# First expert tiles loaded inside the attention stages, shared expert's weights loaded and split inside the routed stage, constants issued from another queue

## The chip, the cores and the metric

The kernel runs on one core of a Trainium2 chip. The metric is the device time of one execution in microseconds (us); the time given is the median of several executions.

## The reference

Two transformer layers over 32 sequences of 256 tokens (8192 tokens, 128 features, f32). Each layer normalises, adds an attention and a mixture of experts to `x`; both branches read the same normalised `xn`.

```python
xn = _layernorm(x)                       # layer 0
x = x + _L0_attn_ref(xn, ...)            # 16 heads of 8, causal
      + _L0_ffn_ref(xn, ...)             # 8 experts, top 2, gelu, 128 -> 512 -> 128
xn = _layernorm(x)                       # layer 1
x = x + _L1_attn_ref(xn, ...)            # one head of 128
      + _L1_ffn_ref(xn, ...)             # one shared expert for all tokens, and 7 routed ones, top 2;
                                         # each silu(x @ gate) * (x @ up) @ down
```

## The kernel before

Each stage is a block in which the five engines run their own instruction lists and meet at a barrier at its end. The stages follow one another: `norm_and_route` of layer 0, `causal_attention`, `expert_tiles` "experts0" (71 tiles), `norm_and_route` of layer 1, `attention`, `expert_tiles` "experts1" (70 tiles), and `expert_tiles` "shared" (32 tiles, the shared expert over all tokens, which also adds the routed rows and writes the output).

During each attention stage GpSimd (POOL) scatters every token's row twice into the DRAM tensor `rows_in`, sorted by expert (`scatter`, L829), so that a routed stage can work in tiles of 256 rows of one expert. Which expert and which rows a tile has is read from SBUF tables into registers of SyncE (SP).

In a routed stage SP's `load(tile)` (L552 to L558) reads the row number, issues the load of the tile's tokens (`tok`, L556, 132 KB), reads the expert, and issues the load of its weights (`pack`, L558, 578 KB in experts0, 768 KB in experts1). There are six buffers (`UNROLL`). The first six loads are issued when the stage begins, the third and later ones each after the tile two places earlier has landed; from the seventh on SP waits until the result of the tile that held the buffer has been taken (`y_kept`).

For each tile TensorE (PE) turns the tokens (`turn`, L588), and VectorE (DVE) splits them into a high and a low half (`split_x`, L701 and L703). The first weights are split likewise: ScalarE (ACT) makes `w_high` (L658), DVE makes `w_low` (L709). Then PE does `hidden` (L612: 12 matmuls in experts0, 24 in experts1), ACT the function, and PE `down` (L623). PE's order is written out: turn(0), turn(1), hidden(0), and then for each tile i: turn(i+1), hidden(i), down(i-1). An engine works its list in order, so hidden(0) stands behind turn(1). POOL sends each result to its rows with indirect DMAs (L802) and at the end of the stage waits for all of them.

The shared stage has one pack. SP loads it when the stage begins (L561), ACT and DVE split it, and DVE then splits the first two tiles of `xnT`, which is in SBUF already. POOL fetches the routed rows (`fetch`, L808).

A stage's starting semaphore values (`START`) are raised by the engines themselves as their first act in it: SP's first load waits for `y_kept`, which DVE raises, and POOL's first fetch for `added`, which DVE raises.

In the first block SP issues the loads of the constants and of the two gates (L1512), and in the next one the eight loads of x.

Of the kernel before, what the change touches and what calls it, by code (L numbers as in the profile page):

```python
# [8 lines left out]
F32 = mybir.dt.float32  # L9
F32R = mybir.dt.float32r  # L10
# [5 lines left out]
P = 128  # L16
# [12 lines left out]
TOP = 2  # L29
# [428 lines left out]

class Tile:
# [42 lines left out]
def expert_tiles(nc, layer, tiles, const, packs, gated, routed, rows_in, rows_out, routing, tag=0, x=None,  # L502
                 xnT=None, out=None):
# [10 lines left out]
    with ExitStack() as ctx:  # L514
# [3 lines left out]
        pack = [sb(f"pack{i}", [P, W]) for i in range(UNROLL if routed else 1)]  # L518
        tok = [sb(f"tok{i}", [P, S, ROW]) for i in range(UNROLL)] if routed else None

        UP = (2 if gated else 1) * HID
        w_high, w_low = ([sb(f"{n}{i}", [P, UP], F32R) for i in range(2 if routed else 1)] for n in ("w_high", "w_low"))
# [17 lines left out]
        tile_in = [sem(f"tile_in{i}") for i in range(UNROLL if routed else 1)]  # L540
# [9 lines left out]
        @block.sync  # L550
        def _(sp):
            def load(tile):  # L552
                i, j = tile.i, tile.place
                sp.wait_ge(y_kept, START + i - (UNROLL - 1))
                r = sp.value_load(routing.row_of_tile[0:1, bass.ds(i, 1)], min_val=0, max_val=rows_in.shape[0] - FT)
                sp.dma_start(tok[j][:], rows_in[bass.ds(r, FT), :].rearrange("(s p) d -> p s d", p=P)).then_inc(tile_in[j], 16)  # L556
                e = sp.value_load(routing.expert_of_tile[0:1, bass.ds(i, 1)], min_val=0, max_val=packs.shape[0] - 1)
                sp.dma_start(pack[j][:], packs[bass.ds(e, 1), :, :].rearrange("e p w -> (e p) w")).then_inc(tile_in[j], 16)  # L558

            if not routed:  # L560
                sp.dma_start(pack[0][:], packs[0, :, :]).then_inc(tile_in[0], 16)  # L561
                sp.wait_ge(tile_in[0], 16)

                def write(tile):
                    sp.wait_ge(added, START + tile.i + 1)
                    sp.dma_start(out[bass.ds(tile.i * FT, FT), :].rearrange("(s p) d -> p s d", p=P),
                                 x[:, bass.ds(S * tile.i, S), :]).then_inc(written, 16)

                over_tiles(sp, 0, tiles, write)
                sp.wait_ge(written, 16 * tiles)  # L570
                return
            for semaphore in tile_in:
                sp.sem_inc(semaphore, START)
            for i in range(UNROLL):
                if i > 1:
                    sp.wait_ge(tile_in[i - 2], Tile(0, i - 2).loaded())
                load(Tile(0, i))
            over_tiles(sp, UNROLL, tiles, load)

        @block.tensor  # L580
        def _(pe):
# [9 lines left out]
            def hidden(tile):  # L591
# [5 lines left out]
                pe.wait_ge(w_ready, i + 1 if routed else 1)  # L597
# [33 lines left out]
            if not routed:  # L631
                pe.wait_ge(tile_in[0], 16)
# [16 lines left out]
        def _(act):  # L649
            def split_w(tile):  # L650

                i, j = tile.i, tile.place
                if routed:
                    act.wait_ge(tile_in[j], tile.loaded())
                    act.wait_ge(hid_ready, START + PER_TILE * (i - 1))
                else:
                    act.wait_ge(tile_in[0], 16)
# [21 lines left out]
            split_w(Tile(0, 0))  # L679
            if routed:  # L680
# [3 lines left out]

                split_w(Tile(0, 1))
# [7 lines left out]
        def _(dve):  # L693
# [86 lines left out]
            if not routed:  # L780
                split_w(Tile(0, 0))
# [8 lines left out]
            take_y(Tile(0, tiles - 1))  # L790

# [29 lines left out]
def scatter_of(nc, xn, rows, routing, scattered, zero):  # L821
# [19 lines left out]
    return scatter, wait_for_all, zero_pads  # L841


def causal_attention(nc, x, xnT, const, const_bf, w_q, w_k, w_v, b_qk, b_v, w_out, b_out, stacks, members,
                     zeroed, routing, scatter, scattered_all, zero_pads):
# [21 lines left out]
    with ExitStack() as ctx:  # L867
# [214 lines left out]
        def _(sp):  # L1082
# [54 lines left out]
            sp.wait_ge(pads_zeroed, 16 * (routing.experts + 1))  # L1137
            sp.wait_ge(max_in, 16 * BATCH)
# [186 lines left out]
def attention(nc, x, xnT, const, w_q, w_k, w_v, routing, scatter, scattered_all, zero_pads):  # L1325
# [3 lines left out]
    with ExitStack() as ctx:  # L1329
# [81 lines left out]
        def _(sp):  # L1411
# [4 lines left out]
            sp.wait_ge(pads_zeroed, 16 * (routing.experts + 1))  # L1416
            for i in range(XT):
                sp.wait_ge(xT_in[i], 16 * BATCH // XT)
# [67 lines left out]
def program(nc, x_in, constants, gate0, gate1, att0, att1, packs0, packs1, out):  # L1486
# [6 lines left out]
    with ExitStack() as ctx:  # L1493
# [24 lines left out]

        with ExitStack() as layer:
# [15 lines left out]
            causal_attention(nc, x, xnT0, const, const_bf, *parts, stacks, members, members_zeroed, routing0, *scatter_of(nc, xn, rows_in, routing0, scattered[0], zero))  # L1535
        expert_tiles(nc, "experts0", NT0, const, packs0, False, True, rows_in, rows_out, routing0, tag=TAGS[0])
        xnT = sb("xnT", [P, TOKENS])
        routing1 = Routing(ctx, nc, "routing1", E1, NT1)
        with ExitStack() as layer:
            parts = [layer.enter_context(nc.sbuf_tensor(f"att1_w{i}", list(a.shape), F32)) for i, a in enumerate(att1)]  # L1540
            scatter1, scattered_all1, zero_pads1 = scatter_of(nc, xn, rows_in, routing1, scattered[1], zero)
# [10 lines left out]
            attention(nc, x, xnT, const, *parts, routing1, scatter1, scattered_all1, zero_pads1)  # L1552
        expert_tiles(nc, "experts1", NT1, const, packs1[0:E1], True, True, rows_in, rows_out, routing1, tag=TAGS[1])
        expert_tiles(nc, "shared", TOKENS // FT, const, packs1[E1:E1 + 1], True, False, None, rows_out, routing1,
                     x=x, xnT=xnT, out=out)
# [42 lines left out]
```

## Time and profile before

| | us |
|---|---|
| median of 3 runs | 1642.31 (1641.78 to 1642.39) |
| the profiled execution's own time | 1637.75 |
| its span, first to last instruction | 1636.1 |
| TensorE (PE) busy | 1445.5 (88%) |
| VectorE (DVE) busy | 1144.7 (70%) |
| ScalarE (ACT) busy | 806.1 (49%) |
| GpSimd (POOL) busy | 753.9 (46%) |
| mean granted TensorE clock | 0.949 of full speed |

The profile is one execution. Its span leaves out 1.65 us around the first and last instruction. A busy share is a mean over stages that have different limits, so a change in one stage is judged from the rows of that stage. The clock is given as a share of 2.4 GHz; 0.50 in a stretch means the lower level, 1.2 GHz.

### The profile page before, as it was taken

The page shows a single profiled execution, that of the slowest core. Times are in us where ns is not written, and L with a number is a line of the kernel's source. Part 1 is how long each engine was busy: PE and PEld are TensorE (multiplying, and loading weights), DVE is VectorE, ACT ScalarE, POOL GpSimd, SP SyncE. Part 2 cuts the span into 40 slices and gives each one's busy share as a digit, 9 for nine tenths or more (in the row PEclk, how much of TensorE's full clock was granted, in tenths as well). Part 3 has the DMA queues.
Part 4 walks back from the last instruction along what each step waited for, and adds up shares of the span by engine and source line. Part 5 has one row for each costly group of instructions (what it writes and reads, how often), then busy time and mean ns, then how long its engine had stood idle before and what let it go on. Part 6 is the DMA issues. An engine that isn't in the chain of part 4 may idle for free. (4 is left out here: it accounts for less than half of the span.)

```text
span 1636.1 us, 37157 instructions
## 1 busy us (share of the span) xinstructions
PE 1445.5 (88%) x11608; PEld 1224.4 (75%) x11608; DVE 1144.7 (70%) x3225; ACT 806.1 (49%) x1695; POOL 753.9 (46%) x880
## 2 busy tenths in 40 slices
PE   4659999999999977999993558897999999987999
PEld 4635555555555547999992547896999999987998
DVE  7776766667667635777775954556888888865777
ACT  4316665666566655666664724553444444432222
POOL 1036666666666633555552167761444444441110
PEclk9999999999999998999996558998999999998999
DMA  5167777776766707888883423326676666733231
GB/s 158 65 176 197 183 183 190 203 176 178 196 171 179 178 22 234 250 254 247 249 242 124 165 102 103 99 82 190 215 221 213 217 214 213 223 98 101 83 87 58
DMA packets 193686, 275.71 MB, mean 169 GB/s; under 512 B 22672, under 2 KB 154256, under 8 KB 193584
## 3 DMA queue, kind: packets, MB, share of 16 engines
q1 hardware_dynamic: 173488, 229.72, 50.1%
q0 software_dynamic: 20096, 44.73, 8.1%
q8 instruction: 51, 0.84, 0.2%
q14 instruction: 51, 0.42, 0.1%
HBM read 193.29 MB, written 71.63 MB: 162 GB/s over the span
## 5 line engine op out<-in xcount | busy, mean ns | idle before, releaser
L802 POOL DMA_INDIRECT rows_out<-experts_y,experts_target x282 | 289.1, 1025 | 342.2 <-DVE experts_y L756 191.4
L1222 DVE TENSOR_REDUCE att_maxima<-att_bank_s 128x2 f32<-128x512 f32 (+1 forms) x384 | 257.3, 686 | 128.9 <-PE att_bank_s L961 128.7
L829 POOL DMA_INDIRECT rows_in<-xn,routing_slot x256 | 247.6, 967 | 118.5 <-issue 61.6
L623 PE MATMUL experts_y_ps<-experts_pack,experts_hT 128*128 128x128 f32 x2256 | 274.6, 275 | 0.0
L623 PEld LDWEIGHTS experts_y_ps<-experts_pack,experts_hT 128*128 128x128 f32 x2256 | 264.3, 192 | 0.0
L612 PE MATMUL experts_hid_ps<-experts_x_high,experts_w_high 128*128 128x256 f32 x844 | 251.4, 298 | 0.0
L612 PE MATMUL experts_hid_ps<-experts_x_high,experts_w_low 128*128 128x256 f32 x844 | 239.4, 284 | 0.0
L612 PE MATMUL experts_hid_ps<-experts_x_low,experts_w_high 128*128 128x256 f32 x844 | 239.3, 283 | 0.0
L1164 ACT ACTIVATE att_probs_a<-att_bank_t 128x512 f32<-128x512 f32 x256 | 152.5, 599 | 165.3 <-PE att_bank_t L990 165.3
L990 PE MATMUL att_bank_t<-member,att_k_dense 98*128 98x512 f32 x384 | 184.7, 483 | 2.1 <-ACT att_probs_a L1164 1.1
L957 PE MATMUL att_bank_s<-member,att_q_dense 96*128 96x512 f32 x384 | 171.2, 449 | 12.9 <-DMA member<-stacks 7.5
L666 ACT ACTIVATE experts_silu<-experts_hid_ps 128x512 f32<-128x512 f32 x140 | 83.7, 598 | 177.9 <-PE experts_hid_ps L612 177.9
L612 PEld LDWEIGHTS experts_hid_ps<-experts_x_low,experts_w_high 128*128 128x128 f32 x844 | 162.5, 192 | 0.0
L612 PEld LDWEIGHTS experts_hid_ps<-experts_x_high,experts_w_high 128*128 128x128 f32 x844 | 162.3, 192 | 0.0
L612 PEld LDWEIGHTS experts_hid_ps<-experts_x_high,experts_w_low 128*128 128x128 f32 x844 | 162.0, 192 | 0.0
L673 ACT ACTIVATE experts_hT<-experts_hid_ps,experts_pack 128x256 f32<-128x256 f32 x284 | 111.2, 474 | 93.1 <-PE experts_hid_ps L612 93.1
L1290 POOL TENSOR_SCALAR_AFFINE_SELECT att_probs_a<-att_probs_a 128x512 f32<-128x512 f32 x128 | 81.4, 636 | 119.8 <-ACT att_probs_a L1164 119.4
L709 DVE TENSOR_TENSOR experts_w_low<-experts_pack,experts_w_high 128x512 fp32r<-128x512 f32 (+1 forms) x141 | 133.4, 946 | 0.9 <-ACT experts_w_high L658 0.9
L658 ACT ACTIVATE experts_w_high<-experts_pack 128x512 fp32r<-128x512 f32 (+1 forms) x141 | 119.6, 849 | 28.3 <-DMA experts_pack<-in_packs 25.0
L961 PE MATMUL att_bank_s<-const_bf 128*128 128x256 bf16 (+1 forms) x384 | 124.6, 325 | 0.0
L717 DVE TENSOR_TENSOR experts_hT<-experts_hid_ps,experts_silu 128x512 f32<-128x512 f32 x140 | 95.8, 687 | 16.2 <-PE experts_hid_ps L612 16.0
L961 PEld LDWEIGHTS att_bank_s<-const_bf 128*128 128x128 bf16 x384 | 37.9, 99 | 89.6 <-issue 88.3
(194 smaller groups left out, 2903.6 us busy)
## 6 DMA issues: line engine op xcount, KB each, us to landing
experts_pack<-in_packs SPq DMA_DIRECT2D x70, 768.0 KB, 4.5
experts_pack<-in_packs SPq DMA_DIRECT2D x71, 578.0 KB
member<-stacks SPq DMA_DIRECT2D x256, 96.0 KB
experts_tok<-rows_in SPq DMA_DIRECT2D x141, 132.0 KB, 2.5
stacks<-att_parts SPq DMA_DIRECT2D x64, 256.0 KB
att_q_dense<-stacks SPq DMA_DIRECT2D x32, 384.0 KB
att_k_dense<-stacks SPq DMA_DIRECT2D x32, 384.0 KB
xnT<-route_xnT_now SPq DMA_DIRECT2D x16, 512.0 KB, 2.6
```

The source lines that it names most:

```text
L612: last = nc.tensor.matmul(bank[:, c, :], w_half[:, o:o + P], x_half[:], start=(c + n == 0), stop=(c == 1 and n == 2), skip_group_check=True)
L623: last = nc.tensor.matmul(y_ps[j % 2][:, s, :], hT[j % 2][:, c, s * P:(s + 1) * P], wp(j)[:, o + c * D:o + (c + 1) * D], start=(c == 0), s ...
L658: nc.scalar.activation(w_high[j % 2][:], wp(j)[:, 0:UP], ACT.Copy).then_inc(w_high_set, 1)
L673: last = nc.scalar.activation(hT[j % 2][:, 2 * half + c, :], hid_ps[2 * (j % 2) + half][:, c, :], ACT.Gelu, bias=wp(j)[:, b:b + 1])
L709: nc.vector.tensor_tensor(w_low[j % 2][:], wp(j)[:, 0:UP], w_high[j % 2][:].bitcast(F32), ALU.subtract).then_inc(w_ready, 1)
L802: nc.gpsimd.indirect_dma_start(rows_out, at, y[j % NY][:, s, :], None).then_inc(y_out[j % NY], 16)
L829: nc.gpsimd.indirect_dma_start(rows, at, xn[:, t, :], None).then_inc(scattered, 16)
L957: nc.tensor.matmul(bank[:].rearrange("p (m k) -> p m k", m=len(members)), q_dense[s % 2][0:S_ROWS, g, t * P:(t + 1) * P], k_member[s % 2][ ...
L961: nc.tensor.matmul(bank[:, :, t * P:(t + 1) * P], ident_bf, const_bf[:, C_MB:C_MB + P].unsqueeze(1).to_broadcast([P, len(members), P]), st ...
L990: nc.tensor.matmul(bank_t[u % 2][:].rearrange("p (m q) -> p m q", m=2 if place < 2 else HM), keys, queries, start=True, stop=True, skip_gr ...
L1164: nc.scalar.activation(into, bank_t[u % 2][:].rearrange("p (m q) -> p m q", m=2 if place < 2 else HM), ACT.Exp, scale=HS ** -0.5).then_inc ...
L1222: nc.vector.reduce_max(maxima[s % 2][:, t, members[0]:members[-1] + 1, g], bank_s[u % 3][:].rearrange("p (m k) -> p m k", m=len(members)), ...
```

## The change

1. `FirstTiles` holds the buffers and semaphores of the first two tiles (`AHEAD`) of each routed stage. They are allocated ahead of the attention stage, and at the end of SP's list in that stage `load_first` waits until all scatters have landed and issues the two tiles' loads. In the routed stage SP begins with tile 2.
2. `SharedWeights` puts the shared expert's pack into the memory of `xn`, which nothing reads after the scatters of layer 1. SP issues its load in experts1 behind the load of tile 5; ACT makes `w_high` at the end of its list there, DVE makes `w_low` at the end of its own. In the shared stage the load, the waits for it and the split are gone. The call at the end of DVE's list stands in `expert_tiles` for both stages, so DVE makes `w_low` once more at the end of the shared stage.
3. The constants and gates are issued by ACT instead of SP.

```diff
+class FirstTiles:
...
+    def load(self, sp, routing, rows_in, packs):
+        for i in range(AHEAD):
+            load_tile(sp, routing, rows_in, packs, i, self.tok[i], self.pack[i], self.tile_in[i])
...
+class SharedWeights:
+    def __init__(self, ctx, nc, xn, packs):
...
+        self.pack = xn[:].rearrange("p t d -> p (t d)")[:, 0:pack_cols(True)]
...
+    def load(self, sp):
+        sp.dma_start(self.pack, self.packs[0, :, :]).then_inc(self.pack_in, 16)
+    def take_high(self, act):
+        act.wait_ge(self.pack_in, 16)
+        self.nc.scalar.activation(self.w_high, self.pack[:, 0:2 * HID], ACT.Copy).then_inc(self.high_set, 1)
+    def take_low(self, dve):
+        dve.wait_ge(self.high_set, 1)
+        self.nc.vector.tensor_tensor(self.w_low, self.pack[:, 0:2 * HID], self.w_high.bitcast(F32),
+                                     ALU.subtract).then_inc(self.low_set, 1)
+        dve.wait_ge(self.low_set, 1)
...
             if not routed:
-                sp.dma_start(pack[0][:], packs[0, :, :]).then_inc(tile_in[0], 16)
-                sp.wait_ge(tile_in[0], 16)
...
-            for i in range(UNROLL):
+            for i in range(AHEAD, UNROLL):
                 if i > 1:
                     sp.wait_ge(tile_in[i - 2], Tile(0, i - 2).loaded())
                 load(Tile(0, i))
+            if shared is not None:
+                shared.load(sp)
             over_tiles(sp, UNROLL, tiles, load)
...
                 functions(Tile(0, tiles - 1))
+                if shared is not None:
+                    shared.take_high(act)
...
-            if not routed:
-                split_w(Tile(0, 0))
             prepare(Tile(0, 0))
...
             take_y(Tile(0, tiles - 1))
+            if shared is not None:
+                shared.take_low(dve)
...
+    def load_first(sp):
+        sp.wait_ge(scattered, 16 * TOP * TILES)
+        first.load(sp, routing, rows, packs)
...
             sp.wait_ge(pads_zeroed, 16 * (routing.experts + 1))
+            load_first(sp)
...
-            @block.sync
-            def _(sp):
+            @block.scalar
+            def _(act):
                 for dst, src in ((const[:], constants), (gates[0][:], gate0), (gates[1][:], gate1)):
-                    sp.dma_start(dst, src).then_inc(const_in, 16)
+                    act.dma_start(dst, src).then_inc(const_in, 16)
```

How SP's list changes between causal_attention and experts0. Before, the two branches that end the attention and enter experts0 stand ahead of the first tile's loads:

```order
L1120 DMA member<-att_max_rows 2x16x256
L867 UNCONDITIONAL_BRANCH
L550 UNCONDITIONAL_BRANCH
L555 TENSOR_LOAD routing_row_of_tile
L555 ISA x2
L556 ISA
L556 DMA experts_tok<-rows_in 128x2x132
L557 TENSOR_LOAD routing_expert_of_tile
L557 ISA x2
L558 ISA
L558 DMA experts_pack<-in_packs 128x1156
```

In the change the same place holds the second of the first two tiles, then the branches, then tile 2 (`experts_first_` is the memory of tiles 0 and 1):

```order
L479 DMA experts_first_tok<-rows_in 128x2x132
L480 TENSOR_LOAD routing_expert_of_tile
L480 ISA x2
L481 ISA
L481 DMA experts_first_pack<-in_packs 128x1156
L918 UNCONDITIONAL_BRANCH
L602 UNCONDITIONAL_BRANCH
L478 TENSOR_LOAD routing_row_of_tile
L478 ISA x2
L479 ISA
L479 DMA experts_tok<-rows_in 128x2x132
```

What moved is tiles 0 and 1, from behind the branches to ahead of them; tile 2 stands now where tile 0 stood. The same holds between `attention` and experts1, where the load into `xn` stands besides behind that of tile 5.

How DVE's list changes between experts1 and shared. Before, the split of the shared weights stands behind the branches, ahead of the first split of `xnT`:

```order
L756 COPY experts_y<-experts_y_ps 128x256
L514 UNCONDITIONAL_BRANCH
L692 UNCONDITIONAL_BRANCH
L709 TENSOR_TENSOR shared_w_low<-shared_pack,shared_w_high 128x1024
L701 CAST shared_x_high<-xnT 128x256
L703 TENSOR_TENSOR shared_x_low<-xnT,shared_x_high 128x256
```

In the change it stands ahead of them:

```order
L802 COPY experts_y<-experts_y_ps 128x256
L505 TENSOR_TENSOR shared_w_low<-xn,shared_w_high 128x1024
L565 UNCONDITIONAL_BRANCH
L738 UNCONDITIONAL_BRANCH
L747 CAST shared_x_high<-xnT 128x256
L749 TENSOR_TENSOR shared_x_low<-xnT,shared_x_high 128x256
```

The split is now the last work of DVE in the routed stage, and the split of `xnT` the first in the shared one.

## Rows read from the trace of the kernel before

**Rows 1.** Busy time of each engine in experts0 and experts1, granted clock, DMA share.

```profile
core 0: us, PE busy (x) PEld busy (x) DVE busy (x) ACT busy (x) POOL busy (x), PEclk, DMA share, GB/s
...
612.30:873.30 261.00, 246.50 (x2130) 245.91 (x2130) 172.21 (x639) 149.60 (x356) 135.99 (x142) 0.97 0.78 234
...
1113.00:1470.30 357.30, 343.50 (x2940) 342.92 (x2940) 296.40 (x770) 158.99 (x211) 153.15 (x140) 0.98 0.66 207
```

**Rows 2.** All waits of PE in experts0 and experts1: total, times, longest.

```profile
PE experts_turned L588 <- DMA experts_pack<-in_packs: 12.0, 2, 9.8
...
PE experts_turned L588 <- DMA experts_pack<-in_packs: 9.9, 2, 7.7
```

**Rows 3.** Start of experts0 in order of time: start, duration, engine, line, [idle before].

```profile
615.84 0.44 SPq L556 DMA_DIRECT2D experts_tok<-rows_in  x1
...
620.85 0.69 PE L588 MATMUL experts_turned<-const,experts_tok 128*128 128x128 f32 x2 [9.84 <-DMA experts_pack<-in_packs]
...
622.38 0.68 DVE L709 TENSOR_TENSOR experts_w_low<-experts_pack,experts_w_high 128x512 fp32r<-128x512 f32 x1
...
624.05 0.56 PE L612 MATMUL experts_hid_ps<-experts_x_high,experts_w_high 128*128 128x256 f32 x1
...
626.75 0.63 PE L588 MATMUL experts_turned<-const,experts_tok 128*128 128x128 f32 x2
...
630.87 0.38 PE L588 MATMUL experts_turned<-const,experts_tok 128*128 128x128 f32 x2
```

**Rows 4.** SP's token loads of tiles 3 and 4 in experts0.

```profile
624.39 0.39 SPq L556 DMA_DIRECT2D experts_tok<-rows_in  x1
...
627.06 0.39 SPq L556 DMA_DIRECT2D experts_tok<-rows_in  x1
```

**Rows 5.** Start of experts1 in order of time.

```profile
1114.32 0.41 SPq L556 DMA_DIRECT2D experts_tok<-rows_in  x1
...
1119.90 0.69 PE L588 MATMUL experts_turned<-const,experts_tok 128*128 128x128 f32 x2 [7.69 <-DMA experts_pack<-in_packs]
...
1121.43 1.22 DVE L709 TENSOR_TENSOR experts_w_low<-experts_pack,experts_w_high 128x1024 fp32r<-128x1024 f32 x1
...
1123.14 0.56 PE L612 MATMUL experts_hid_ps<-experts_x_high,experts_w_high 128*128 128x256 f32 x1
...
1127.62 0.38 PE L588 MATMUL experts_turned<-const,experts_tok 128*128 128x128 f32 x2
```

**Rows 6.** SP's last issue in causal_attention, and POOL's last scatter in attention.

```profile
588.77 0.62 SPq L1120 DMA_DIRECT2D member<-att_max_rows  x1
...
1097.96 0.95 POOL L829 DMA_INDIRECT rows_in<-xn,routing_slot  x1 [0.30 <-issue]
```

**Rows 7.** End of experts1 and start of shared in order of time.

```profile
1468.35 0.96 POOL L802 DMA_INDIRECT rows_out<-experts_y,experts_target  x1 [0.31 <-issue]
...
1474.63 4.38 POOL L808 DMA_DIRECT2D shared_got<-rows_out  x6 [5.33 <-DVEq L767]
...
1480.08 0.28 DVE L701 CAST shared_x_high<-xnT 128x256 fp32r<-128x256 f32 x1
...
1480.93 0.55 PE L612 MATMUL shared_hid_ps<-shared_x_high,shared_w_high 128*128 128x256 f32 x1 [15.31 <-DVE shared_x_low L703]
```

**Rows 8.** Stretches of 1 us with a change of granted clock, columns as in group 1.

```profile
628.00:629.00 1.00, 1.00 (x10) 1.00 (x9) 0.30 (x1) 1.00 (x3) 0.00 (x0) 0.87 0.86 325
...
1116.00:1117.00 1.00, 0.00 (x0) 0.00 (x0) 0.00 (x0) 0.00 (x0) 0.00 (x0) 0.69 0.83 116
...
1126.00:1127.00 1.00, 1.00 (x8) 1.00 (x7) 0.69 (x1) 0.00 (x0) 0.00 (x0) 0.69 0.95 285
```

**Rows 9.** DMA traffic by queue from 613 to 621 us: packets, MB, share.

```profile
q1 hardware_dynamic: 708, 0.95, 43.6%
```

**Rows 10.** A result's send by POOL in experts1, beside DVE's split.

```profile
1134.66 1.22 POOL L802 DMA_INDIRECT rows_out<-experts_y,experts_target  x1 [0.30 <-issue]
```

**Rows 11.** DVE's first work on x, at the start of the kernel.

```profile
11.24 1.58 DVE L254 BATCH_NORM_STATS2 route_stats<-x 128x6 f32<-128x128 f32 x8
```

**Rows 12.** DVE's last work in the kernel.

```profile
1632.57 1.26 DVE L168 SCALAR_TENSOR_TENSOR x<-shared_got,routing_weight,x 128x128 f32<-128x128 f32 x4
```

More of the change, by code:

```diff
@@ L502, in expert_tiles @@
 def expert_tiles(nc, layer, tiles, const, packs, gated, routed, rows_in, rows_out, routing, tag=0, x=None,
-                 xnT=None, out=None):
+                 xnT=None, out=None, first=None, shared=None):
     ident = const[:, C_ID:C_ID + P]
@@ L517, in expert_tiles @@
         sem = lambda n: ctx.enter_context(nc.semaphore(f"{layer}_{n}"))
-        pack = [sb(f"pack{i}", [P, W]) for i in range(UNROLL if routed else 1)]
-        tok = [sb(f"tok{i}", [P, S, ROW]) for i in range(UNROLL)] if routed else None
+        pack = first.pack + [sb(f"pack{i}", [P, W]) for i in range(AHEAD, UNROLL)] if routed else [shared.pack]
+        tok = first.tok + [sb(f"tok{i}", [P, S, ROW]) for i in range(AHEAD, UNROLL)] if routed else None
         UP = (2 if gated else 1) * HID
-        w_high, w_low = ([sb(f"{n}{i}", [P, UP], F32R) for i in range(2 if routed else 1)] for n in ("w_high", "w_low"))
+        w_high, w_low = ([sb(f"{n}{i}", [P, UP], F32R) for i in range(2)] for n in ("w_high", "w_low")) if routed else (
+            [shared.w_high], [shared.w_low])
         x_high, x_low = ([sb(f"{n}{i}", [P, FT], F32R) for i in range(2)] for n in ("x_high", "x_low"))
@@ L539, in expert_tiles @@
         half_added, added, written = (sem(n) for n in ("half_added", "added", "written")) if not routed else (None,) * 3
-        tile_in = [sem(f"tile_in{i}") for i in range(UNROLL if routed else 1)]
+        tile_in = first.tile_in + [sem(f"tile_in{i}") for i in range(AHEAD, UNROLL)] if routed else None
         y_out = [sem(f"y_out{i}") for i in range(NY)] if routed else None
@@ L652, in split_w @@
                 i, j = tile.i, tile.place
[L653 to L657, printed above, removed]
+                act.wait_ge(tile_in[j], tile.loaded())
+                act.wait_ge(hid_ready, START + PER_TILE * (i - 1))
                 nc.scalar.activation(w_high[j % 2][:], wp(j)[:, 0:UP], ACT.Copy).then_inc(w_high_set, 1)
@@ L818, in _, with scatter_of @@
                     pool.wait_ge(y_out[i % NY], Tile(0, i).stored())
-def scatter_of(nc, xn, rows, routing, scattered, zero):
+def scatter_of(nc, xn, rows, routing, scattered, zero, first, packs):
     def scatter(pool, first, end):
@@ L1322, with attention @@
 EARLY = TOP * 18
-def attention(nc, x, xnT, const, w_q, w_k, w_v, routing, scatter, scattered_all, zero_pads):
+def attention(nc, x, xnT, const, w_q, w_k, w_v, routing, scatter, scattered_all, zero_pads, load_first):
     ident = const[:, C_ID:C_ID + P]
@@ L1416, in _ @@
             sp.wait_ge(pads_zeroed, 16 * (routing.experts + 1))
+            load_first(sp)
             for i in range(XT):
@@ L1517, in load_weights @@
             pool.wait_ge(att_in[layer], 16 * len(arrays))
+        firsts = ctx.enter_context(ExitStack())
+        first0 = FirstTiles(firsts, nc, "experts0", False)
         with ExitStack() as layer:
@@ L1551, in program @@
                            results=(rows_out, routing0))
-            attention(nc, x, xnT, const, *parts, routing1, scatter1, scattered_all1, zero_pads1)
-        expert_tiles(nc, "experts1", NT1, const, packs1[0:E1], True, True, rows_in, rows_out, routing1, tag=TAGS[1])
+            attention(nc, x, xnT, const, *parts, routing1, scatter1, scattered_all1, zero_pads1, load_first1)
+        shared = SharedWeights(ctx, nc, xn, packs1[E1:E1 + 1])
+        expert_tiles(nc, "experts1", NT1, const, packs1[0:E1], True, True, rows_in, rows_out, routing1, tag=TAGS[1], first=first1, shared=shared)
         expert_tiles(nc, "shared", TOKENS // FT, const, packs1[E1:E1 + 1], True, False, None, rows_out, routing1,
-                     x=x, xnT=xnT, out=out)
+                     x=x, xnT=xnT, out=out, shared=shared)
 def kernel(L0_attn_encodings, L0_attn_attn_W, L0_attn_attn_b, L0_attn_out_W, L0_attn_out_b, L0_ffn_Wg, L0_ffn_W1, L0_ffn_b1,
```

39 lines of the change are left out of this document (26 added, 13 removed).

## The prediction

> **What bounds the kernel now.** I read the profile in this order: busy times by stage, PE's waits, then the timeline around each stage's start. In the routed stages PE is busy nearly throughout: 246.5 us of 261.0 for 71 tiles, 343.5 of 357.3 for 70 [rows 1]. That is 3.47 and 4.91 us of PE's work a tile. Within them PE waits only at the beginning: twice in each, for a tile's load, 12.0 us in experts0 and 9.9 in experts1 [rows 2]. In the shared stage it waits once, 15.31 us [rows 7]. So PE sets these stages, and what starts PE earlier moves everything behind it, since the stages follow one another. The reader is to see that each wait has two parts: the barrier (nobody's load, not touched by the change) and the load and split behind it.
>
> **Experts0.** SP's first issue is at 615.84. It follows a wait for `y_kept`, which DVE raises on entering the stage, so DVE and SP have left the barrier by then. I take 615.84 as the latest start of PE's first turn in the change. Before, the turn is at 620.85, `w_low` ends at 623.06 (622.38 + 0.68), 2.21 later, and hidden(0) takes 2.70 us (624.05 to 626.75) [rows 3]. With tiles 0 and 1 in place hidden(0) starts by 618.05 and ends by 620.75. What is late next is tile 2. SP issues it where it issued tile 0, so it lands where tile 0 did, at 620.85. Turn(2) moves from 626.75 to 620.85: 5.90 us. Up to there the barrier's exact end doesn't matter, as PE waits for tile 2.
>
> From turn(2) to turn(3) PE took 4.12 us (626.75 to 630.87 [rows 3]). The clock granted then was the lower level until 628.26: 0.87 in that microsecond is 0.26 us at 0.5 [rows 8], 4.2 us after PE resumed at 624.05. So 1.5 us of the stretch ran at half speed; at full speed it is 3.4. In the change the rise comes about 0.8 us after turn(2) if the resumption at about 617.5 counts, and 4.2 us after it if PE's short wait for tile 2 begins it anew: 3.8 to 5.5 us. The gain at turn(3) is 5.90 + 4.12 less that: 4.5 to 6.2. I take 5.4, near the middle.
>
> Does PE catch up with the loads? Before, SP issued tile 3 at 624.39 and tile 4 at 627.06, each some 0.7 us after tiles 1 and 2 had landed [rows 4], so at 623.7 and 626.4. In the change these are the landings of tiles 3 and 4. PE needs them at about 625.5 and 3.47 later, 628.9. Both are there.
>
> **Experts1.** By the same steps: SP's first issue at 1114.32, `w_low` ends 2.75 us after the first turn (1121.43 + 1.22, less 1119.90), and hidden(0) takes 4.48 (1123.14 to 1127.62) [rows 5]. If the first turn is at 1113.9, hidden(0) starts at 1116.65. The clock fell at about 1116.4 and was back at 1126.6, 3.5 us after hidden(0) began [rows 8]. If it falls again, hidden(0) ends at 1121.1; tile 2, landed at 1119.9, isn't waited for, and turn(2) moves from 1127.62 by 6.5. With the turn at 1114.32 it is 6.1, and with 4.2 us of low clock instead of 3.5, 5.7. If the clock holds, hidden(0) takes 4.48 - 3.5/2 = 2.7, PE waits for tile 2, and the gain is 7.7. I take 6.4: two small turns in four idle microseconds are nearer to idling.
>
> **Are the first tiles there in time?** In causal_attention SP's last issue ends at 589.4 [rows 6]. Four register reads with four issues, some 0.8 + 0.4 us each by SP's rows, end near 594, and the load needs 5 us (615.84 to 620.85 [rows 3]): 599, against a stage end at 612.3. In attention the last scatter ends at 1098.9 [rows 6]. Giving it 5 us to land too, SP is through at 1108.7, and tile 1 has landed by 1113.7, when it is needed near 1115. So both loads cost nothing, hidden by the attention's last steps; without that cover tile 1 would cost what it is late. Behind `load_first` SP has only closing waits for transfers that landed earlier.
>
> **Shared.** POOL's first fetch at 1474.63 was released by DVE's entry into the stage [rows 7]. DVE's first split then starts at 1474.63 instead of 1480.08, and PE follows 0.85 us later (1480.93 less 1480.08): 1475.48, a gain of 5.45. The fetches keep their place, and the pack's 768 KB no longer run beside them.
> The split moves into experts1, beside POOL's last sends, which end the stage. With DVE at `w_low` a send took 1.22 us [rows 10] where one alone took 0.96 [rows 7]: 0.26 off the gain, 5.2. The Trainium skill, SBUF — State Buffer, "Who interferes with whom", goes further: a DVE instruction with two SBUF inputs and a GpSimd one that reads SBUF lock each other out for a whole instruction. By that the send could be late by all of `w_low`, and the sum would be 1 us smaller.
> The bounds: a send late by all 1.22 us of `w_low` [rows 5], 4.2; and DVE in the stage one POOL issue, 0.96, earlier than the fetch shows, 6.4.
> ACT's `w_high` comes after its last function, with PE's down and POOL's sends still to do: nothing. The load into `xn` stands behind tile 5 and ahead of tile 6, which PE needs six tiles of 4.91 us in: nothing. DVE's second `w_low` begins at 1633.83 (1632.57 + 1.26 [rows 12]) and ends at 1635.05, while the last output is under way until the span's end at 1636.1: nothing; without that cover, 1.2.
>
> **Constants.** DVE's first work on x, at 11.24, has no idle time ahead of it [rows 11]: it follows DVE's memsets, which follow the first barrier. Only a shift of that barrier would count. Three issues of 0.4 us [rows 3, 4] move from SP to ACT; the trace has no issue by ACT. Between nothing and twice as long the barrier moves by 1.2 us either way. I take 0.
>
> **Sum.** 5.4 + 6.4 + 5.2 = 17.0 us. Against the profiled execution's own 1637.75 (span 1636.1) that is 1620.8. That execution was 4.6 us below the median of the runs, so I take the gain from the median: 1642.3 - 17.0 = 1625.3. The bounds 4.5 + 5.7 + 4.2 = 14.4 and 6.2 + 7.7 + 6.4 = 20.3, with 1 us for the start, give 1621 to 1629.
>
> **The rivals.**
> *The wait moves to tile 2 and after.* PE takes up its gain only as fast as the loads behind come. For it: SP still waits for tile 2 before it issues tile 4, and the DMA share in experts0 is 0.78 [rows 1]. Against it: the margins above, 1.8 and 2.5 us. If tiles land so late that each routed stage gains no more than one tile's work, it is 3.47 + 4.91 + 5.2 = 13.6, so 1628.7; at 2 us for each routed stage and half of the shared gain, 1635.7.
> *More than forecast.* The clock holds into experts1, DVE enters early and ACT issues fast: 20.3 + 1.2, 1620.8 and below.
> *The barrier, not the load, is the wait.* If an engine gets into the new stage only when the load used to land, nothing is gained, about 1641. For it: the 3.5 us from the end of causal_attention, 612.3 [rows 1], to SP's first issue hold no work, and PE's own first act is unseen. Against it: DVE's semaphores were up by 615.84 and 1114.32, and from 613 to 621 the only queue that moved bytes was that of data loads [rows 9]. The Trainium skill, Runtime: NRT & Kernel Launch, "Instruction fetch mechanics", is the rule on this side: a taken branch out of the instructions at hand stalls its engine until a DMA has brought the target. By that rule PE would come late and the gain shrink towards nothing; the queue's rows don't show such a fetch here.
> *Slower, by the clock.* PE now starts, waits, and starts again. If the lower clock is granted on for several tiles, each costs 3.47 us more in experts0: five tiles cancel the 17 us, eight make it 1653. Against it: it rose 4.2 and 3.5 us after PE resumed [rows 8].
>
> **How the numbers follow.** Forecast 0.71; wait moves on 0.15; more 0.05; nothing 0.05; slower 0.04. The predicted time is 1625.3. 1618 to 1632 leaves out half of the second case, the last two, and a little of the third: 0.19. A change within 0.2% (3.3 us) is about what a measurement of this kernel can't tell from none. All of the first three cases lie below 1639: faster 0.91, same 0.05, slower 0.04.
>
> **What would show it.** Right: PE's first turns near 615.5 in experts0 and near 1108.5 in experts1 (1113.9 less the first gain); one wait of PE left in experts0, under 1 us, for tile 2; PE's first matmul of shared some 0.85 us after DVE's first split there; the tiles after the third 5.4, then 11.8, then 17 us earlier. Wrong: turns later than 616 with tiles 0 and 1 landed (the barrier), PE waits for tiles 3 to 5 (the loads), the low clock for more than 5 us in experts0, or a last send of POOL that starts over 0.5 us late.

## The result, and the profile after

The changed kernel took 1619.5 us (median of 1619.43, 1619.50 and 1621.66) against 1642.31 before: ratio 0.9868, 95% interval 0.9855 to 0.9882, a gain of 21.7 us by that ratio (19.4 to 23.8; the two medians alone lie 22.8 apart). The forecast was 17.0 us and 1625.3, with a range of 1618 to 1632. The profiled execution has a span of 1617.9 us; it is 18.2 shorter than the profiled one of before (1636.1).

Where did the time come from? The same instruction, looked up in both traces, stands 1.6 us later at the end of causal_attention, then 4.7 us earlier through experts0, 11.7 earlier through experts1 and 18.2 earlier through shared: three steps of 6.3, 6.8 and 6.5 us, one loss of 1.6 ahead of them, and 0.25 more between experts0 and experts1. Busy times by stage first (columns as in [rows 1]); both stretches begin about where those of [rows 1] do and end with the stage's last send:

```profile
613.90:868.60 254.70, 246.58 (x2130) 245.49 (x2130) 172.30 (x639) 149.88 (x356) 136.38 (x143) 0.98 0.79 234
1108.00:1458.60 350.60, 343.13 (x2940) 342.55 (x2940) 297.53 (x771) 159.83 (x212) 153.34 (x140) 0.99 0.66 208
...
```

PE's work is the same (246.5 and 343.5 us in [rows 1]); the stretches around it are shorter by 6.3 and 6.7. What PE waits for at the start of experts0, and at that of experts1 and shared (total, times, longest):

```profile
PE experts_turned L636 <- DVEq L808: 4.1, 1, 4.1
...
PE experts_turned L636 <- DVE experts_x_low L749: 1.1, 1, 1.1
...
PE experts_turned L636 <- DMA experts_pack<-in_packs: 0.4, 1, 0.4
```

```profile
PE shared_hid_ps L661 <- DVE shared_x_low L749: 9.2, 1, 9.2
PE experts_turned L636 <- DVEq L808: 1.7, 1, 1.7
PE experts_turned L636 <- DVE experts_x_low L749: 1.1, 1, 1.1
```

Of the 12.0 and 9.9 us for loads [rows 2], 0.4 is left, for tile 2 of experts0. The rest of PE's waiting is the step from stage to stage (L808 is DVE's first semaphore in the new stage) and, in each routed stage, one wait for the split of x, since turn(1) needs `turned` free. The starts in order of time, experts0 beside [rows 3], experts1 beside [rows 5], shared beside [rows 7]:

```profile
616.79 0.66 PE L636 MATMUL experts_turned<-const,experts_first_tok 128*128 128x128 f32 x2 [4.15 <-DVEq L808]
...
617.32 0.40 SPq L479 DMA_DIRECT2D experts_tok<-rows_in  x1
...
619.07 0.55 PE L661 MATMUL experts_hid_ps<-experts_x_high,experts_w_high 128*128 128x256 f32 x1
...
622.38 0.68 PE L636 MATMUL experts_turned<-const,experts_tok 128*128 128x128 f32 x2 [0.41 <-DMA experts_pack<-in_packs]
...
626.20 0.38 PE L636 MATMUL experts_turned<-const,experts_tok 128*128 128x128 f32 x2
```

```profile
1109.00 0.41 PE L636 MATMUL experts_turned<-const,experts_first_tok 128*128 128x128 f32 x2 [1.72 <-DVEq L808]
1109.42 0.39 SPq L479 DMA_DIRECT2D experts_tok<-rows_in  x1
1110.24 1.22 DVE L755 TENSOR_TENSOR experts_w_low<-experts_first_pack,experts_w_high 128x1024 fp32r<-128x1024 f32 x1
1111.56 0.55 PE L661 MATMUL experts_hid_ps<-experts_x_high,experts_w_high 128*128 128x256 f32 x1 [0.68 <-issue]
1115.88 0.38 PE L636 MATMUL experts_turned<-const,experts_tok 128*128 128x128 f32 x2
```

```profile
1454.09 0.96 POOL L848 DMA_INDIRECT rows_out<-experts_y,experts_target  x1 [0.30 <-issue]
1454.25 1.22 DVE L505 TENSOR_TENSOR shared_w_low<-xn,shared_w_high 128x1024 fp32r<-128x1024 f32 x1
1455.35 0.96 POOL L848 DMA_INDIRECT rows_out<-experts_y,experts_target  x1 [0.31 <-issue]
1456.62 0.96 POOL L848 DMA_INDIRECT rows_out<-experts_y,experts_target  x1 [0.30 <-issue]
1462.26 0.29 DVE L747 CAST shared_x_high<-xnT 128x256 fp32r<-128x256 f32 x1 [6.79 <-PEq L679]
...
1462.91 1.52 POOL L854 DMA_DIRECT2D shared_got<-rows_out  x2 [5.33 <-DVEq L813]
...
1463.07 0.58 PE L661 MATMUL shared_hid_ps<-shared_x_high,shared_w_high 128*128 128x256 f32 x1 [9.19 <-DVE shared_x_low L749]
```

Stretches of 1 us with a change of the granted clock (PE's busy time and instructions, clock, DMA share, GB/s), beside [rows 8]:

```profile
622.00:623.00 1.00, 0.62 (x3) 0.50 0.98 235
623.00:624.00 1.00, 1.00 (x10) 0.93 0.78 301
1111.00:1112.00 1.00, 0.44 (x2) 0.63 0.87 116
1114.00:1115.00 1.00, 1.00 (x8) 0.67 1.01 297
...
1466.00:1467.00 1.00, 1.00 (x9) 0.88 0.92 307
```

At the start and at the end of the kernel nothing changed: DVE's first work on x stands 0.04 us later than in [rows 11]. Its last addition starts at 1614.34, and the second split behind it lies beside the last output; from the addition to the end of the span it is 3.5 us, as in [rows 12] (1636.1 less 1632.57).

```profile
11.28 0.42 DVE L254 BATCH_NORM_STATS2 route_stats<-x 128x6 f32<-128x128 f32 x2
...
1614.34 1.26 DVE L168 SCALAR_TENSOR_TENSOR x<-shared_got,routing_weight,x 128x128 f32<-128x128 f32 x4
1615.52 1.22 DVE L505 TENSOR_TENSOR shared_w_low<-xn,shared_w_high 128x1024 fp32r<-128x1024 f32 x1
```

### The profile page after: what moved, and what is told of

Read it like the earlier page. It is cut to its first block and busy times, and to the rows that moved or that the text cites. A ratio compares the mean times of both kernels' runs of the same rounds, so it can differ in the third digit from the quotient of the medians.

```text
span 1617.9 us, 37130 instructions
## 1 busy us (share of the span) xinstructions
PE 1446.1 (89%) x11608; PEld 1223.5 (76%) x11608; DVE 1146.2 (71%) x3226; ACT 806.4 (50%) x1695; POOL 756.0 (47%) x880
## 5 line engine op out<-in xcount | busy, mean ns | idle before, releaser
L672 PE MATMUL experts_y_ps<-experts_pack,experts_hT 128*128 128x128 f32 x1488 | 181.0, 275 | 0.0
L672 PEld LDWEIGHTS experts_y_ps<-experts_pack,experts_hT 128*128 128x128 f32 x1488 | 174.2, 192 | 0.0
L717 ACT ACTIVATE experts_hT<-experts_hid_ps,experts_pack 128x256 f32<-128x256 f32 x188 | 73.8, 475 | 62.9 <-PE experts_hid_ps L661 62.9
L419 PE MATMUL route_turned<-const,xn 128*128 128x128 f32 x128 | 31.4, 427 | 78.4 <-ACT xn L381 78.4
L710 ACT ACTIVATE shared_silu<-shared_hid_ps 128x512 f32<-128x512 f32 x64 | 38.3, 598 | 120.7 <-PE shared_hid_ps L661 119.1
```

The lines of the kernel that those rows point to most:

```text
L672: last = nc.tensor.matmul(y_ps[j % 2][:, s, :], hT[j % 2][:, c, s * P:(s + 1) * P], wp(j)[:, o + c * D:o + (c + 1) * D], start=(c == 0), s ...
L710: nc.scalar.activation(silu[half][:], hid_ps[2 * half][:], ACT.Silu).then_inc(silu_ready, 1)
```

## The experiments

My theory (A) is that each part gains by itself, where its load stood, and that what the whole gain shows beyond the sum is scatter of the stages between. The rivals are that the parts gain only together, that the step between the stages, not the load, is the wait, and that the loads behind the second tile set the pace.

Times of one kernel scatter by some 5 us here, so I compare by stretches of PE's time, each read from one profile. A stretch ends where the next stage's first PE row starts, less the idle time ahead of it: after the change, experts1's ends at 1463.07 - 9.19 = 1453.88 and attention's at 1109.00 - 1.72 = 1107.28, so experts1 with its start takes 346.60. Shared is counted to the start of its last run of products, and the rest is all that is left up to there.

| kernel | experts0 with its start | experts1 with its start | shared with its start | the rest |
|---|---|---|---|---|
| before | 258.50 | 353.41 | 162.72 | 853.7 |
| before again (e1) | 258.66 | 353.31 | 162.75 | 854.5 |
| constants only (e5) | 258.77 | 355.58 | 163.27 | 855.8 |
| experts0 only (e2) | **252.09** | 353.77 | 162.76 | 856.4 |
| experts1 only (e3) | 259.17 | **346.89** | 162.73 | 854.8 |
| shared only (e4) | 259.99 | 353.89 | **156.43** | 855.7 |
| the change | **252.19** | **346.60** | **156.23** | 855.1 |
| the change again (e9) | **251.96** | **346.70** | **156.28** | 856.3 |
| one tile ahead (e6) | 255.78 | 350.32 | **156.39** | 857.9 |

**The kernel before, unchanged (e1).**

> The kernel before once more, unchanged, for a profile from the same chip as the parts. Theory A (the chip, not the kernel, set the profiled 1637.75 us apart from the median of 1642.31): the ratio is 1.000, the time near 1642, and its span is some 4 us longer than 1636.1, spread over causal_attention or the stages rather than at one of the stage starts. Theory B (one stage start comes out differently from run to run): the 4 us stand in one place, a stage start. If it is near 1637.7 again, the gain by spans, 18.2 us, is the one to compare with the forecast of 17.0.

Median 1641.37 (1638.59 to 1644.1), ratio 1.0007 (0.9998 to 1.0017); its profiled span is 1637.0. Neither theory holds as put, for the 4 us did not appear: that profile is 0.9 us longer than the first, 0.7 of it in causal_attention. All executions of the kernel before lie between 1637.7 and 1644.2 us, so the 4.6 us between the first profile and its median are scatter.

**Experts0, experts1 and shared alone (e2, e3, e4).** Each takes the lines of one part from the change; the other stages and the constants are as before.

```diff
-        expert_tiles(nc, "experts0", NT0, ..., tag=TAGS[0])
+        expert_tiles(nc, "experts0", NT0, ..., tag=TAGS[0], first=first0)
...
-        expert_tiles(nc, "experts1", NT1, ..., tag=TAGS[1])
+        expert_tiles(nc, "experts1", NT1, ..., tag=TAGS[1], first=first1)
...
+        shared = SharedWeights(ctx, nc, xn, packs1[E1:E1 + 1])
```

> Only the first two tiles of experts0 are loaded by the attention stage; the rest is as before. Theory A (each part gains where its load stood, and the parts add up): the gain is the one read from the two traces, 4.67 us plus the 1.63 us by which causal_attention ended later, 6.3 us, so a ratio near 0.9962; the forecast had 5.4 (0.9967). Theory B (the parts help or hinder one another, or the later end of causal_attention belongs to this part): 4.7 us or less, 0.9971. Theory C (the barrier): nothing, 1.000.

> Only the first two tiles of experts1 are loaded ahead. Theory A: 6.8 to 7.1 us from the shift of the tiles between the traces, a ratio near 0.9958; the forecast had 6.4 (0.9961). Theory B (it counts only because PE comes in from a shorter experts0): less than 6 us. Theory C (the barrier): nothing, 1.000. PE's first turn stands 1.7 us after its last work in attention, and hidden(0) runs at the lower clock from its second matmul on for some 3 us.

> Only the shared expert's weights are loaded and split in experts1. Theory A: 6.5 us as the shift between the traces has it, a ratio near 0.9960; the forecast had 5.2 (0.9968). Theory B (a send of POOL is held up by the split of w_low): the last send starts over 0.5 us later than before's distance from the last y and the gain is near 4.2 to 5.2. The second split at the end costs nothing: the span ends as far behind DVE's last addition as before, 2.3 us.

Ratios 0.9961 (0.9946 to 0.9975), 0.9969 (0.9956 to 0.9981) and 0.9965 (0.9951 to 0.9979): medians of 1634.4, 1635.0 and 1635.19 against 1640.48. In the table each part shortens its own stretch by as much alone as in the change, within 0.3 us, and no other by more than they scatter. Theory A holds, and the barrier as the wait is out. Theory B of e4 is out too: POOL's last sends took 0.96 us in e4 as in the change, and the last one began 2.3 us behind the last copy of y, as before. One side of e3's expectation missed: the clock fell at 1115.0, ahead of PE's first turn at 1115.65 and not at hidden(0)'s second matmul.

**The constants alone (e5).**

```diff
-            @block.sync
-            def _(sp):
+            @block.scalar
+            def _(act):
                 for dst, src in ((const[:], constants), ...):
-                    sp.dma_start(dst, src).then_inc(const_in, 16)
+                    act.dma_start(dst, src).then_inc(const_in, 16)
```

> Only the three constants are loaded by ACT's queue instead of SP's; the rest is as before. Theory A: nothing, a ratio of 1.000 within what the kernel before scatters by itself (e1: 1638.6 to 1644.1), and DVE's first work on x within 0.1 us of 11.24. Theory B (this part gives what the other three parts leave of the whole gain, 2 to 4 us): 0.998.

1640.06 against 1640.51, ratio 0.9996 (0.9987 to 1.0006), and DVE's first work on x is at 11.28. That is theory A: this part gives nothing.

**One tile ahead instead of two (e6).**

```diff
-AHEAD = 2
+AHEAD = 1
```

> The change with one tile loaded ahead in each routed stage instead of two (AHEAD = 1). Theory A (PE waits for the tile that is late next, and for nothing behind it): tile 1 is issued where tile 2 was, at about 617.3 and 1109.4 on the clock of the changed kernel's trace, and lands 5 to 5.6 us later; PE's second turn waits for it, hidden(0) starts 3.6 and 3.8 us later than with two tiles, and the stretch from the end of attention to the end of experts0 is 255.7 us instead of 252.1, that of experts1 350.5 instead of 346.7: 7.4 us slower than the changed kernel, a ratio to before near 0.992. Theory B (the loads behind set the pace, so that the second tile ahead is worth nothing): as fast as the changed kernel, 0.988.

1628.9 us, ratio 0.9928 (0.9910 to 0.9945). The stretches are 255.78 and 350.32, where 255.7 and 350.5 were expected. PE's two first turns of experts0 with SP's loads of tiles 1 and 2:

```profile
619.12 0.66 PE L636 MATMUL experts_turned<-const,experts_first_tok 128*128 128x128 f32 x2 [4.15 <-DVEq L808]
619.59 0.41 SPq L479 DMA_DIRECT2D experts_tok<-rows_in  x1
...
621.95 0.39 SPq L479 DMA_DIRECT2D experts_tok<-rows_in  x1
...
624.79 0.69 PE L636 MATMUL experts_turned<-const,experts_tok 128*128 128x128 f32 x2 [5.01 <-DMA experts_pack<-in_packs]
```

PE waits 5.0 us for the tile that is late next and, by its waits, for none behind it. The second tile ahead is worth 3.7 and 3.6 us, over half of each gain.

**The step to the shared stage (e7, e8, e11).** PE still waits 9.2 us there. e7 moves POOL's wait for the last sends into the shared stage, e8 the first two splits of x into experts1, e11 does both.

```diff
-                for i in range(tiles - NY, tiles):
-                    pool.wait_ge(y_out[i % NY], Tile(0, i).stored())
...
             if not routed:
+                for i in range(shared.tiles - NY, shared.tiles):
+                    pool.wait_ge(shared.y_out[i % NY], Tile(0, i).stored())
                 over_tiles(pool, 0, tiles, fetch)
...
                 shared.take_low(dve)
+                shared.take_x(dve, xnT)
```

> The changed kernel, with POOL's wait for its last sends to land moved out of the end of experts1 to the start of the shared stage, ahead of the first fetch. Theory A (that wait, and not the work of an engine, is what the stage's end waits for): the last send is issued at 1457.6 and moves bytes until 1459, so DVE's first split and PE's first matmul of shared come 1.5 us earlier behind the end of experts1 (9.2 us between them in the changed kernel, 7.7 here), and the whole 1.5 us faster. Theory B (the step between the stages takes its time from somewhere else): nothing. Theory C (the fetches, now later than PE, hold DVE's additions): the gain is given back in the shared stage, which then takes longer than 150.8 us.

> The changed kernel, with the splits of the shared stage's first two tiles of x moved behind that of the weights at the end of experts1. Theory A: PE's first matmul of shared comes when PE itself enters the stage, no later than DVE did (1462.26), so 0.8 us earlier (9.2 us behind experts1 becomes 8.4), and POOL's last sends are not longer than 0.96 us. Theory B (PE enters later than DVE, or the step ends last at PE): nothing.

> The changed kernel with both edits on the step to the shared stage: POOL's wait for the last sends moved into the shared stage, and the first two splits of x moved into experts1. Theory A (they add up): PE's first matmul of shared 7.1 us behind experts1's last instead of 9.2 (1.5 by the one, 0.6 by the other), of which 0.3 to 0.7 is given back at the lower clock, as with each alone: 1.4 us faster than the changed kernel. Theory B (with the wait for the sends gone, the step ends on DVE's splits, which go on until 3 us after the last y): 7.7 us and 1 us faster at most.

PE's first matmul of shared stands 7.70, 8.62 and 7.14 us behind experts1's last, with 7.7, 8.4 and 7.1 expected. In e8 the last send took 1.13 us, where 0.96 was expected: it began while DVE made a split of x. That is 0.17 of the 0.2 by which e8 missed. Rows of the three kernels in this order:

```profile
1458.95 0.96 POOL L852 DMA_INDIRECT rows_out<-kept_y,kept_target  x1 [0.31 <-issue]
1463.10 0.29 DVE L751 CAST shared_x_high<-xnT 128x256 fp32r<-128x256 f32 x1 [5.30 <-PEq L683]
...
1463.91 0.58 PE L665 MATMUL shared_hid_ps<-shared_x_high,shared_w_high 128*128 128x256 f32 x1 [7.70 <-DVE shared_x_low L753]
```

```profile
1459.26 1.13 POOL L864 DMA_INDIRECT rows_out<-experts_y,experts_target  x1 [0.30 <-issue]
...
1465.14 0.55 PE L673 MATMUL shared_hid_ps<-shared_x_high,shared_w_high 128*128 128x256 f32 x1 [8.62 <-DVEq L825]
```

```profile
1462.19 0.55 PE L677 MATMUL shared_hid_ps<-shared_x_high,shared_w_high 128*128 128x256 f32 x1 [7.14 <-DVEq L829]
```

The start comes earlier about as expected, but part of that is given back. The stretches with the start are 155.41, 155.95 and 155.12 us, against 156.25 in the change: 0.8, 0.3 and 1.1 gained of 1.5, 0.6 and 2.05. It goes to the clock, as the table below shows, not to the fetches (theory C of e7). The times, 1621.58, 1621.37 and 1620.11, with ratios 0.9884, 0.9879 and 0.9870 (0.9853 to 0.9888), don't tell these kernels from the change. By experts1 and shared with their starts e11 is the fastest: 501.87 us, against 502.83 in the change.

**PE kept at work ahead of the shared stage (e10, e12).** e10 is the change with 46 matmuls whose results nothing reads, e12 is e11 with 30.

```diff
             down(Tile(0, tiles - 1))
+            if routed and shared is not None:
+                for k in range(46):
+                    nc.tensor.matmul(hid_ps[0][:, 0, :], w_high[0][:, 0:P], x_high[0][:], ...)
```

> The changed kernel with 46 matmuls more at the end of PE's work in experts1; their results go to a bank that nothing reads any more. PE works until 1459.3 instead of 1453.9 on the clock of the changed kernel's trace, about as long as POOL's last sends move bytes. Theory A (the lower clock in the shared stage, 3 us of it in the changed kernel, comes from the 9.2 us in which PE has no work): PE is without work for 3.8 us only; in the step to experts1, with 1.7 us and then 1.1 us without work, the clock fell 3.7 us after attention's last matmul ended, so it may fall late or not at all here, and the shared stage gains up to 1.5 us. Theory B (the clock falls all the same, or the step is what counts): no gain. Theory C (PE is now what the step waits for): PE's first matmul of shared comes later than 9.2 us behind experts1's last own matmul, and it is slower.

> Both edits, and 30 matmuls more at the end of PE's work in experts1, which fill 3.5 us until POOL's last send is issued. Theory A: PE is without work for 3.6 us ahead of the shared stage instead of 7.1; if the clock then stays at the upper level until PE's first matmul, the shared stage takes 1.5 us less than in the changed kernel, and the whole is 2.9 us faster than it. Theory B (the clock falls in those 3.6 us): as fast as with both edits alone, 1.4 us faster than the changed kernel.

The times are 1620.88 and 1621.26, ratios 0.9872 (0.9854 to 0.9890) and 0.9874 (0.9855 to 0.9893), which is theory B. In e10 PE was without work for 3.67 us instead of 9.19, its first matmul came as far behind experts1's own last one as in the change (9.2 us), and the clock fell at its return all the same. In e12, with 3.54 us without work, it fell 1.4 us ahead of PE's return (1462.2 against 1463.62). The clock rows of e10 and then those of e7, e8, e11 and e12 (columns as in the clock rows above):

```profile
1465.95 0.58 PE L661 MATMUL shared_hid_ps<-shared_x_high,shared_w_high 128*128 128x256 f32 x1 [3.67 <-DVE shared_x_low L752]
```

```profile
1464.00:1465.00 1.00, 0.00 (x0) 1.00 0.00 0
1465.00:1466.00 1.00, 0.05 (x1) 0.96 0.00 0
1466.00:1467.00 1.00, 1.00 (x5) 0.50 0.00 0
1469.00:1470.00 1.00, 1.00 (x9) 0.83 0.89 303
```

```profile
1468.00:1469.00 1.00, 1.00 (x8) 0.68 0.90 234
1469.00:1470.00 1.00, 1.00 (x10) 0.98 0.96 344
1467.00:1468.00 1.00, 1.00 (x9) 0.73 0.83 324
1462.00:1463.00 1.00, 0.00 (x0) 0.60 0.00 0
1469.00:1470.00 1.00, 1.00 (x10) 0.98 0.87 307
```

A clock of 0.83 in e10's last row is 0.34 us at 0.5, so PE ran at the lower level until 1469.34, 3.4 us after it resumed. The other kernels are counted in the same way. All times are in us; the second and third columns are counted from experts1's own last matmul, and the last two are against the change.

| kernel | PE's first matmul of shared | upper level back | PE at the lower level | half of what that is over 3.2 | shared longer, from its first matmul on |
|---|---|---|---|---|---|
| before | 15.31 | 19.4 | 4.1 | 0.45 | 0.37 |
| the change | 9.19 | 12.4 | 3.2 | | |
| e8 | 8.62 | 12.5 | 3.9 | 0.35 | 0.29 |
| e7 | 7.70 | 12.4 | 4.7 | 0.75 | 0.67 |
| e11 | 7.14 | 12.5 | 5.35 | 1.1 | 0.94 |
| e10 | 9.18 | 12.6 | 3.4 | 0.1 | 0.09 |
| e12 | 7.13 | 12.5 | 5.4 | 1.1 | 0.97 |

The last two columns agree, so the clock accounts for nearly all by which the shared stage differs behind its start. The second and third columns show why about half of each earlier start is given back: in the six kernels of the table in which PE returned 7.1 to 9.2 us behind experts1's last matmul, the upper level was back at 12.4 to 12.6 whenever PE returned. What PE did earlier, it did at the lower level.

**The change again (e9).**

> The changed kernel once more, unchanged, against the kernel before on the same chip and in more rounds. Theory A (the gain is the sum of the three stage starts; what lies beyond it in the first comparison, 21.7 us, is the scatter of the attention stages): the sum of the parts' stretches read from the profiles, 6.7 + 6.9 + 6.35 = 19.9 us, a ratio of 0.9879, and attention0 anywhere between 527 and 531 us. Theory B (the parts together give 2 us more than alone): 0.9868.

The median is 1621.34 against 1641.92, ratio 0.9879 (0.9860 to 0.9899), 19.9 us. That is theory A's figure, though the interval holds theory B's as well; the table of stretches speaks for A.

## Why the prediction came out as it did

The mechanism was in the main as forecast: three starts, each shortened by its load, nothing from the constants, no new wait behind the third tile. The sum was too small. The columns of the table give 6.7, 7.1 and 6.4 us, by the medians of the rows with a part (two tiles ahead; for shared, e6 counts with them) and without it: 20.2 in all, where 5.4 + 6.4 + 5.2 = 17.0 stood. What the first comparison has beyond that, 1.5 us, lies within the scatter: the rest, in which no part was to gain, runs from 853.7 to 857.9 us. The two first profiles show it the other way: 6.3 + 6.8 + 6.5 = 19.6 by the stretches, less 1.4 by which the rest was longer, is the 18.2 between the spans.

The rest may not be as free of the change as theory A has it. Some 2 us of its scatter lie in `attention` and go with the clock. In eight of the fourteen profiles the upper level was back 5.7 to 6.8 us behind the stage's first matmul, and the stage took 128.0 to 128.7 us; in the other six it was back at 11.1 to 12.3, and the stage took 129.8 to 130.7. Below are a row of before, where the stage began at 984.09, and one of e10, where it began at 979.17. All six are among the eight runs with two tiles of experts0 loaded ahead, and none is among the six other runs. So the earlier end of experts0 may cost 2 us there in many executions. That it does is not shown: there is one profile of each run, and the whole gain, 21.7 us in one comparison and 19.9 in the other (e9), lies around the 20.2.

```profile
990.00:991.00 1.00, 0.46 (x2) 0.96 0.21 68
991.00:992.00 1.00, 1.00 (x7) 0.76 0.06 21
```

- **Experts0.** PE's first turn, at 616.79, lies past the 616 that was to speak for the barrier, but causal_attention ended 1.63 us later in this profile; less that, it is 615.16, near the 615.5 forecast. Turn(2) was to move by 5.90. Corrected by the same 1.63, it moved by 6.00 (626.75 + 1.63 - 622.38). Mis-sized was the next term, turn(2) to turn(3): I put the rise of the clock between two bounds and took the middle, about 4.6 us. It took 3.82. The clock rose at 623.14 (0.93 in that microsecond is 0.14 us at 0.5), 0.8 us after turn(2) and 4.1 after hidden(0) began: the early bound, and the 0.41 us of waiting for tile 2 did not begin the lower level anew. In part that is luck: with the same two tiles the rise came from 2.5 us (e9) to 5.8 us (e11) behind the start of hidden(0), and experts0 took 251.96 us in e9 and 253.10 in e11.
- **Experts1.** PE's first turn stands 1.72 us behind attention's last matmul, as forecast (1113.9 less 1112.21), and ahead of SP's first issue, so SP's issue, which I had allowed for as the latest entry, did not set it. The clock fell at about 1111.3 and was back at 1114.7, 3.1 us after hidden(0) began where I had 3.5. I had taken 6.4, between 5.7 and 7.7; these two traces give 6.8. The terms were each a little too long: hidden(0) began 2.56 us behind the turn instead of 2.75 and took 4.32 us (1111.56 to 1115.88) instead of 4.48.
- **Shared.** Three small terms all erred to the same side: DVE enters 0.65 us ahead of POOL's fetch, and I had set it level (the bound was 0.96); the last sends were not held up by the split (0.26 taken off), by where they happened to lie, as told below; and the lower clock after the start was 0.9 us shorter, worth 0.4. 5.2 + 0.65 + 0.26 + 0.4 = 6.5.
- **The loads ahead** were hidden, as forecast: PE waited for none of them. The landings that the change's profile shows are at 597.4 (tile 0 of experts0) and 1105.8 (tile 1 of experts1), ahead of the first turns at 616.79 and 1109.00. **PE's waits:** of loads only tile 2's is left, 0.41 us (under 1 forecast), and none for tiles 3 to 5.
- **The rivals.** The wait that moves on to the tiles behind shows only for tile 2; e6 shows what it would look like a tile earlier. The barrier as the wait: the step is there, 4.15 and 1.72 us, but ends before the load used to land. The Trainium skill, Runtime: NRT & Kernel Launch, "Instruction fetch mechanics", let one look for a late PE; PE's turn came 0.53 and 0.42 us ahead of SP's first issue, and in experts1 1.72 us behind its last work in attention, so no stall longer than that was there. The rival of a lower clock over several tiles did not come true: in experts0 it lasted 4.1 us from the start of hidden(0), counted as in the prediction (6.4 from the first turn). The sign of more than 5 us did show in e11, at 5.8 us, where experts0 took about 1 us more. After a start of shared it lasted 5.4 us at most.
- **The sends beside the split.** A send that begins while DVE makes a split from two SBUF inputs is longer: it takes 0.96 us and what is then left of the split, less some 0.13 (nothing more when less than that is left). In the rows below 0.67 us of `w_low` was left, and the send took 1.51. Nine sends of experts1 took 1.48 us or more, so [rows 10], with 0.26, is not the most. A split that begins within a send is not longer and leaves the send at 0.96. The Trainium skill, SBUF — State Buffer, "Who interferes with whom", says that a DVE instruction with two SBUF inputs contends with a GpSimd one that reads SBUF. The rows agree with it where DVE came first, 1.51 us against 0.96. The change's last sends were spared by luck, as the prediction had not worked out when they fall: the one at 1454.09 had begun 0.16 us ahead of `shared_w_low`, and that at 1455.35 met its last 0.12.

```profile
1175.99 1.21 DVE L755 TENSOR_TENSOR experts_w_low<-experts_pack,experts_w_high 128x1024 fp32r<-128x1024 f32 x1
1176.53 1.51 POOL L848 DMA_INDIRECT rows_out<-experts_y,experts_target  x1 [0.30 <-issue]
```

## What to carry to other kernels

Where the stages of a kernel are bound by one engine, read what that engine waits for at the start of each stage, and split that wait into the step between stages and the load: the load can go into the stage before, and tile by tile, until the next one is there in time (here the first tile and the second were worth about the same). When a term has two bounds, the middle is a guess: here all three were taken near or below the middle, and all three came out above. Compare by stretches of the profile where times scatter by more than the effect.

## What the runs showed of the hardware

- An earlier start does not carry all of its gain through. From the change to e8, e7 and e11 PE came back sooner, the upper level did not, and about half of each gain was lost (0.94 of the 2.05 us in e11). From before to the change it went the other way: PE's pause was 6.1 us shorter, and the lower level behind its return lasted 3.2 us instead of 4.1.
- 46 matmuls ahead of a step, with 3.67 us without work instead of 9.19, did not keep the upper level: it was still granted while PE waited, and fell as PE resumed. With 30 matmuls in e12 it fell during the pause of 3.54 us. What would keep it stays open; no run tried matmuls without a pause.
- An indirect DMA that POOL issues while DVE works from two SBUF inputs took up to 1.51 us instead of 0.96; begun ahead of DVE's instruction, it took 0.96.
- The same instructions of causal_attention took 527.0 to 530.9 us from one profile to the next; why is open. Those of attention took 128.0 to 130.7, and which of the two it was went with the time at which the upper level came back.
